# Two Transformer branches on eight cores: from 512-token passes with plain products to 1024-token tiles with seven products per 2x2 block

### What does this kernel compute?

```python
xn = layernorm(x)                                  # x: (4, 4096, 1024)
# branch 1, a gated recurrence along the sequence
g    = sigmoid(xn @ W_mag.T + b_mag) * 5           # 1024 -> 1024
phi  = random_phases * position * 0.01
mr   = cumsum(g * xn * cos(phi)) / sqrt(cumsum(g) + 1e-8)
mi   = cumsum(g * xn * sin(phi)) / sqrt(cumsum(g) + 1e-8)
pq   = phi + xn @ W_q.T + b_q                      # 1024 -> 1024
rr, ri = mr * cos(pq) + mi * sin(pq), mi * cos(pq) - mr * sin(pq)
ctx  = layernorm(concat[xn * cos(phi), xn * sin(phi), rr, ri]) * ln_g + ln_b   # 4096 wide
a    = gelu(ctx @ W1.T + b1) @ W2.T + b2           # 4096 -> 2048 -> 1024
# branch 2, gated and feed-forward
h = silu((xn @ w1.T) * s1) * ((xn @ w2.T) * s2)    # 1024 -> 4096, twice
h = gelu((h @ h1.T) * h1s)                         # 4096 -> 4096
h = gelu((h @ h2.T) * h2s)                         # 4096 -> 4096
f = (h @ w3.T) * s3                                # 4096 -> 1024
out = x + xn + a + f
```

### What was edited?

The program is written anew. A core works on two tiles of 1024 tokens (two halves of 512 each). The gated products of tile 0 come first, and the work that came ahead of the first pass is cut into small jobs, which the engines take up at fixed places ("hooks", two per unit) between the products of the large stages; that goes for the statistics, the sums over the first half, the recurrence and the layer norm of the context. Q, sigmoid, context and other intermediates go through DRAM.

In the stages h1, h2, w3, w1 and w2 the weight matrix and the activations are taken as 2x2 blocks, and a unit (one output row pair by both token halves) is computed by seven block products instead of eight (Strassen's scheme in Winograd's form): four sums of weight quadrants and five sums of products per unit on VectorE, and four sums per block of activations. These stages issue 10,304 matmuls of 128x128 by 128x512 where the kernel before has 11,776; fw issues 2,048 as before, the prefix and the projections 768 as before, and the sums for layer norms 128 of that size and 256 of half of it. A stage's activations are seven forms of 16 blocks in `TA`, which is full: outputs are written to DRAM (`spill`) and read back, form by form, at the end of the stage. All weights are read in float32, now once per tile, and converted on the way into a ring of nine places of 128x2048 bfloat16. The bfloat16 copies of h1 and h2 are gone.

```diff
+TT = 1024
+C = 512
+S = 256
+NB = 8
...
+STAGES = [("fw", 0), ("sig", 0), ("sig", 1), ("h1", 0), ("proj", 0), ("h2", 0), ("proj", 1), ("w3", 0),
+          ("fw", 1), ("h1", 1), ("h2", 1), ("w3", 1), ("w1", 0), ("w2", 0), ("w1", 1), ("w2", 1)]
+N_OUT = {"h1": 16, "h2": 16, "w3": 4, "w1": 8, "w2": 4}
+N_K = {"h1": 16, "h2": 16, "w3": 16, "w1": 16, "w2": 8}
+SRC = {"h1": "fw", "h2": "spill", "w3": "spill", "w1": "ctx", "w2": "spill"}
+T_KIND = ("h1", "h2", "w1")
...
+RING = 9
...
+        n = N_OUT[kind]
+        for o in range(n):
+            u = U0[_s] + o
+            _items += [(p, u) for p in ("A11", "A21", "A22", "A12", "S1", "S2")]
+            last = o == n - 1
+            if not last:
+                _gone += [("A11", u)] + ([("A22", u - 1)] if o else []) + [("S1", u)]
+                _gone += ([("S2", u - 1)] if o else []) + [("A12", u), ("A21", u)]
+            else:
+                _gone += [("A11", u), ("A22", u - 1), ("S1", u), ("A21", u), ("S2", u - 1), ("A12", u),
+                          ("A22", u), ("S2", u)]
...
+_h = hooks_of(("h2", 0)) + hooks_of(("w3", 0)) + hooks_of(("fw", 1), 2) + hooks_of(("h1", 1))
+_h += hooks_of(("h2", 1)) + hooks_of(("w3", 1)) + hooks_of(("w1", 0)) + hooks_of(("w2", 0))
+_seq = []
+for t in range(2):
+    for n in range(16 * t, 16 * t + 16):
+        _seq += [[("mida", n)], [("midb", n)], [("midc", n)]]
+        if n % 16 == 8:
+            _seq[-2] += [("midstat", 2 * t)]
+    _seq += [[], [("midstat", 2 * t + 1)], []]
+    _seq += [[("norm", t, j)] for j in range(16)] + [[("normlast", t)]]
+for hk, steps in zip(_h, _seq):
+    JOBS[hk] += steps
...
+    TA = sbt("ta", [128, 7 * 16 * C], BF16)
+    WR = sbt("wr", [128, RING * 2048], BF16)
+    SC = sbt("sc", [128, 5 * C], F32)
+    STG = sbt("stg", [128, 14 * C], BF16)
+    ATT = sbt("att", [128, 8704], F32)
...
+        def slot_load(s, i):
+            nxt = next_seven(s)
+            sync.wait_ge(p_m[PROD_OF[i]], U0[s] + N_OUT[s[0]])
+            if SRC[nxt[0]] == "ctx":
+                sync.dma_start(out=ta(i, 0, 16), in_=slot_dram(ctxt_d, nxt[1], i, 16)).then_inc(ld_t[i], 16)
+            else:
+                n = N_OUT[s[0]] - 2
+                sync.dma_start(out=ta(i, 0, n), in_=slot_dram(spill_d, spill_half(s), i, n)).then_inc(ld_t[i], 16)
+        def slot_copy(s, i):
+            n = N_OUT[s[0]]
+            sync.dma_start(out=ta(i, n - 2), in_=stg((U0[s] + n - 2) % 2, i)).then_inc(ld_s[i], 16)
+        def spill(s, o):
+            u = U0[s] + o
+            sync.wait_ge(v_tf, TU[u] + 1)
+            sync.dma_start(out=seven_dram(spill_d, spill_half(s), o, 1),
+                           in_=ap(STG, (u % 2) * 7 * C, [[STGP, 128], [C, 7], [1, C]])).then_inc(st_tf[u % 2], 16)
...
+                n = 128 * N_K[kind]
+                for o in range(N_OUT[kind]):
+                    u = U0[s] + o
+                    for part, quad in (("A11", 0), ("A21", 2), ("A22", 3), ("A12", 1)):
+                        load((part, u), wt_d[kind], 4 * o + quad, n)
...
+            def product(name_m, u, bank, item, i, start):
+                for k in range(nk):
+                    if u == U0[s]:
+                        operand(i, k)
+                    ins = tensor.matmul(psum[bank][:, 0:C], ring_w(item, k), ta(i, k),
+                                        start=(start and k == 0), stop=(k == nk - 1),
+                                        skip_group_check=not start)
+                ins.then_inc(p_m[name_m], 1)
...
+            def m7(u):
+                tensor.wait_ge(v_s3, u + 1)
+                tensor.wait_ge(v_u2, u + 1)
+                product("m7", u, banks(u)[1], ("A21", u), 6, False)
+            def m4(u):
+                tensor.wait_ge(v_u3, u + 1)
+                product("m4", u, banks(u)[1], ("A22", u), 2, False)
...
+            for o in range(n):
+                u = U0[s] + o
+                m1(u)
+                m6(u)
+                if o:
+                    m4(u - 1)
+                m5(u)
+                hook(s, o, 0)
+                if o < n - 1:
+                    if o:
+                        m3(u - 1)
+                    m2(u)
+                    m7(u)
+                    hook(s, o, 1)
+                else:
+                    m7(u)
+                    m3(u - 1)
+                    m2(u)
+                    hook(s, o, 1)
+                    m4(u)
+                    m3(u)
...
+        def mida(n):
+            b = n % 8
+            vector.wait_ge(ld_mg[n % 2], 16 * (n // 2 + 1))
+            n1 = tick(vector.tensor_tensor_scan(out=aw(M_ACC), data0=ab(m_g(n)), data1=ab(m_g(n)),
+                                                initial=vec("ca", b), op0=ALU.add, op1=ALU.bypass))
+            vector.wait_ge(ld_mq, 16 * (n + 1))
+            if n:
+                vector.wait_ge(a_qs, n)
+            turns(aw(M_Q), aw(M_E)).then_inc(v_mph, 1)
+            after(n1)
+            vector.tensor_copy(out=vec("ca", b), in_=aw(M_ACC + C - 1, 1)).then_inc(v_acc, 1)
...
+            def s1_s2(u, w):
+                a11, a21, a22 = ("A11", u), ("A21", u), ("A22", u)
+                vector.wait_ge(ld_w[PLACE[a21]], LANDED[a21])
+                vector.wait_ge(ld_w[PLACE[a22]], LANDED[a22])
+                left(vector, ("S1", u))
+                vector.tensor_tensor(out=ring_all(("S1", u), w), in0=ring_all(a21, w), in1=ring_all(a22, w),
+                                     op=ALU.add).then_inc(v_s1, 1)
+                vector.wait_ge(ld_w[PLACE[a11]], LANDED[a11])
+                left(vector, ("S2", u))
+                vector.wait_ge(v_s1, u + 1)
+                vector.tensor_tensor(out=ring_all(("S2", u), w), in0=ring_all(("S1", u), w), in1=ring_all(a11, w),
+                                     op=ALU.subtract).then_inc(v_s2, 1)
...
+            def s3(u):
+                a11, a21, w = ("A11", u), ("A21", u), 128 * nk
+                vector.tensor_tensor(out=ring_all(a21, w), in0=ring_all(a11, w), in1=ring_all(a21, w),
+                                     op=ALU.subtract).then_inc(v_s3, 1)
...
+            def u2(u):
+                vector.wait_ge(p_m["m6"], u + 1)
+                vector.wait_ge(a_s1, u + 1)
+                vector.tensor_tensor(out=u2b(u), in0=psum[banks(u)[1]][:, 0:C], in1=s1b(u), op=ALU.add
+                                     ).then_inc(v_u2, 1)
...
+            def c21(u):
+                vector.wait_ge(p_m["m4"], u + 1)
+                bank = psum[banks(u)[1]][:, 0:C]
+                vector.tensor_tensor(out=bank, in0=bank, in1=s1b(u), op=ALU.add).then_inc(v_c21, 1)
...
+                n1 = tick(vector.tensor_tensor(out=f[3], in0=f[6], in1=f[0], op=ALU.subtract))
+                vector.wait_ge(ev_c22, TU[u] + 1)
+                n2 = tick(vector.tensor_tensor(out=f[6], in0=f[4], in1=f[6], op=ALU.subtract))
+                after(n1)
+                n1 = tick(vector.tensor_tensor(out=f[1], in0=f[4], in1=f[3], op=ALU.subtract))
+                vector.wait_ge(ev_c21, TU[u] + 1)
+                after(max(n1, n2))
+                vector.tensor_tensor(out=f[2], in0=f[5], in1=f[1], op=ALU.subtract).then_inc(v_tf, 1)
...
+            for o in range(n):
+                u = U0[s] + o
+                if o:
+                    u3(u - 1)
+                    c22(u - 1)
+                s3(u)
+                u2(u)
+                s4(u)
+                if o:
+                    c21(u - 1)
+                hook(s, o, 0)
+                if o < n - 1:
+                    if o:
+                        c12(u - 1)
+                    s1_s2(u + 1, 128 * nk)
+                    if o:
+                        forms(u - 1)
+                    c11(u)
+                    hook(s, o, 1)
+                else:
+                    u3(u)
+                    c22(u)
+                    c12(u - 1)
+                    if follow:
+                        s1_s2(u + 1, 128 * N_K[follow[0]])
+                    forms(u - 1)
+                    c11(u)
+                    hook(s, o, 1)
+                    c21(u)
+                    c12(u)
+                    forms(u)
+        vector.memset(ONES, 1.0 / 1024).then_inc(v_const, 1)
+        vector.memset(vec("eps"), LN_EPS).then_inc(v_const, 1)
```

More of the change, by code:

```diff
@@ new lines @@
+VCOL = {}
+NVEC = 0
+for _nm, _w in VEC:
+    VCOL[_nm] = NVEC
+    NVEC += _w
+EXTRA = [("rpt", 8), ("bqt", 8), ("eps", 1), ("hpi", 1), ("cs", 8), ("cr", 8), ("ca", 8), ("dcos", 40),
+         ("dsin", 40), ("tmp", 32), ("ones", 64)]
+_c = NVEC
+for _nm, _w in EXTRA:
+    VCOL[_nm] = _c
+    _c += _w
+NCST = _c
+STAGES = [("fw", 0), ("sig", 0), ("sig", 1), ("h1", 0), ("proj", 0), ("h2", 0), ("proj", 1), ("w3", 0),
+          ("fw", 1), ("h1", 1), ("h2", 1), ("w3", 1), ("w1", 0), ("w2", 0), ("w1", 1), ("w2", 1)]
@@ new lines, in right_after @@
+def right_after(s):
+    i = STAGES.index(s) + 1
+    return STAGES[i] if i < len(STAGES) else None
+LT_N, LS_N = {}, {}
+_lt = _ls = 0
+for _s in SEVEN:
+    if SRC[_s[0]] != "fw":
+        _lt += 1
```

(220 more changed lines are left out.)

1962 lines of the change are left out of this document (1166 added, 796 removed).

### Where does the old version spend its time?

How to read it: one execution, slowest core, us unless ns; L and a number is a source line. 1 busy time by engine, 2 the same in 40 slices (tenths; PEclk the granted TensorE clock), 3 DMA queues, 4 the chain that set the end, 5 groups by cost and what they waited for, 6 DMA issues and landing times.

```text
span 4823.7 us, 44181 instructions; the slowest of 8 cores (4788.9 to 4823.7 us)
## 1 busy us (share of the span) xinstructions
PE 3465.9 (72%) x15504; PEld 1531.6 (32%) x15504; DVE 1620.8 (34%) x3773; ACT 918.4 (19%) x1243; POOL 399.5 (8%) x756
## 2 busy tenths in 40 slices
PE   3342001112887999978889998887999978899993
PEld 3220000001333444333334443333444433344441
DVE  2364557781012442250234515202344061100003
ACT  2111001220012332201133311011333200111000
POOL 0001000000021000001200000011000000200000
PEclk9996555556998999999999999998999999999997
DMA  2248991998675444476844445767444376844443
GB/s 76 79 116 100 111 116 22 118 110 115 110 118 129 149 149 157 111 136 122 127 136 154 150 151 96 153 111 123 151 155 149 122 133 128 132 148 149 150 147 74
DMA packets 125684, 600.72 MB, mean 125 GB/s; under 512 B 15867, under 2 KB 15900, under 8 KB 78364
## 3 DMA queue, kind: packets, MB, share of 16 engines
q0 software_dynamic: 108288, 545.31, 54.4%
q1 hardware_dynamic: 17180, 52.60, 3.2%
HBM read 866.29 MB, written 75.50 MB: 195 GB/s over the span
## 4 chain that ended last, share of the span: by engine, by line
PE 56%; DMA 21%; DVE 12%; issue 6%; another core or an unknown queue 2%; ACT 2%; DVEq 1%; SPq 0%; POOLq 0%; ACTq 0%; POOL 0%
PE ps L419 53%; DMA wstage<-w_t 10%; DMA wstage<-fw_t 6%; DMA xo<-pos_p 2%; DMA wstage<-wmag_t 1%; DMA wstage<-wq_t 1%; PE ps L477 1%; DMA xo<-x_fm 1%; PE ps L432 1%; ACT big L554 1%; DVE big L751 1%; DVE big L755 1%; DVE big L749 1%; DVE xo L714 1%
## 5 line engine op out<-in xcount | busy, mean ns | idle before, releaser
L419 PE MATMUL ps<-big,wstage 128*128 128x512 bf16 x12032 | 2688.5, 386 | 379.4 <-DMA wstage<-w_t 286.4
L419 PEld LDWEIGHTS ps<-big,wstage 128*128 128x128 bf16 x12032 | 1183.5, 99 | 1884.9 <-issue 539.2
L419 PE MATMUL ps<-xn_hi,wstage 128*128 128x512 bf16 x2560 | 591.2, 387 | 553.2 <-DMA wstage<-wmag_t 311.6
L419 PEld LDWEIGHTS ps<-xn_hi,wstage 128*128 128x128 bf16 x2560 | 244.1, 99 | 900.8 <-issue 646.0
L922 DVE SCALAR_TENSOR_TENSOR big<-ps,svv_s,big 128x512 bf16<-128x512 f32 x128 | 96.1, 751 | 982.4 <-PE ps L419 982.4
L661 ACT ACTIVATE big<-ps,svv_h2s 128x512 bf16<-128x512 f32 x128 | 88.0, 687 | 622.5 <-PE ps L419 622.2
L937 DVE SCALAR_TENSOR_TENSOR obuf<-ps,svv_s,obuf 128x512 f32<-128x512 f32 x32 | 24.0, 750 | 542.5 <-PE ps L419 542.5
L360 POOL DMA_DIRECT2D wstage<-w_t x128 | 67.7, 529 | 1342.8 <-PE ps L419 1323.6
L657 ACT ACTIVATE big<-ps,svv_h1s 128x512 bf16<-128x512 f32 x128 | 88.0, 687 | 469.9 <-PE ps L419 469.3
L360 POOL DMA_DIRECT2D wstage<-fw_t x256 | 135.3, 529 | 395.1 <-PE ps L419 384.6
L646 ACT ACTIVATE big<-ps,svv_s 128x512 f32<-128x512 f32 x128 | 88.0, 687 | 415.5 <-PE ps L419 415.5
(11 more groups left out here) (135 smaller groups left out, 2255.4 us busy)
## 6 DMA issues: line engine op xcount, KB each, us to landing
wstage<-h1b POOLq DMA_DIRECT2D x128, 1024.0 KB, 5.1
wstage<-h2b POOLq DMA_DIRECT2D x128, 1024.0 KB, 5.2
wstage<-w_t POOLq DMA_DIRECT2D x96, 1024.0 KB, 8.9
wstage<-fw_t POOLq DMA_DIRECT2D x256, 256.0 KB, 5.0
h1b<-h_t POOLq DMA_DIRECT2D x32, 1024.0 KB, 159.3
h2b<-h_t POOLq DMA_DIRECT2D x32, 1024.0 KB, 165.7
xo<-x_fm SPq DMA_DIRECT2D x48, 512.0 KB, 4.9
xo<-xp_fm SPq DMA_DIRECT2D x32, 512.0 KB, 3.3
```

What stands on the lines that cost most here:

```text
L419: ins = tensor.matmul(psum[bank][:, 0:M], wchunk(woff + k * 128), mov(k), start=(k == 0), stop=(k == K - 1))
```

### How long did it take before?

| what | before |
|---|---|
| median of three runs | 4811.36 us (4804.61 to 4827.44) |
| profiled execution | 4825.58 us |
| its span | 4823.7 us on the slowest core (4788.9 to 4823.7) |
| TensorE matmul busy | 3465.9 us (72%), 15504 instructions |
| VectorE busy | 1620.8 us (34%), 3773 instructions |
| ScalarE busy | 918.4 us (19%), 1243 instructions |
| software DMA queue | 545.31 MB, 54.4% of 16 engines' span |
| granted TensorE clock | 0.893 to 0.899 on the eight cores |
| chain of waits | PE at L419 53%; DMA wstage<-w_t 10%; DMA wstage<-fw_t 6% |

### Faster or slower?

Run time went down by 30.9%.

The changed kernel takes 3324.51 us (median of ten runs, 3313.81 to 3528.8) where the kernel before takes 4821.14 us (median of ten runs, 4804.61 to 5255.24): a ratio of 0.6906 (95% interval 0.6891 to 0.6920). The forecast was 3,260 us, in a range of 3,080 to 3,520.

A forecast was written before the change was run, and what follows sets the result against it. The prediction took TensorE's matmul pace as the bound: 2,889 us of matmuls plus 40 for the start, 150 at stage ends, 100 from VectorE and 80 for crowded transfers and the tail gave 3,260 us, range 3,080 to 3,520.

The forecast's parts named there:

- A matmul costs 0.216 us, 13,376 of them 2,889 us: TensorE over the whole kernel: 13,120 large matmuls, 128 for sums and 256 half-size, at 0.216 us, give 2,889 us.
- The saved products are worth their full time: Large products: 1,472 dropped, only the remaining matmuls counted at 0.216 us each, with waits as separate terms.
- The first wait for weights of w1 begins at 1,175 us: Kernel before: TensorE's first w1 weight wait starts only at 1174.57 us, after much VectorE, DMA and halved-clock time.
- 40 us until the first products: Start of the changed kernel: an estimated 40 us added until the first products run.
- 150 us at the ends of stages: Stage ends: reading back 12.8 MB leaves about 20 us uncovered, eight times, less where projections lie between; 150 us.
- the 180 assumed: Read-back at stage ends: perhaps 180 GB/s, half of about 360 as weights take the rest; 71 us for 12.8 MB.
- The 49 us: Stage ends: some 14 block products cover 49 us of the 71 us read-back.
- 100 us from VectorE, up to 21.6 of 24.2 us per unit: Units: VectorE's sums, forms and two recurrence steps fill up to 21.6 of 24.2 us, in fixed order; 100 us added.
- 80 us for crowded transfers and the tail: Crowded DMA stretches and tail: engines busy with converted weights and plain traffic but not quite the bound; 80 us added.
- The way to a slower kernel: VectorE's sums and TensorE's products wait in turn instead of overlapping: 2,889 plus about 1,960 gives 4,850 us; slower 0.02.

### Why was the prediction right, and which step of it was short?

The main cause of the gain is that the work which stood ahead of the passes no longer keeps TensorE waiting: of 1,491 us of span, 1,045 come from the stretch before the first stage (1,165 us before, 37 after, less the matmuls in it), 318 from 1,472 fewer matmuls, and 128 from fewer or shorter waits elsewhere.

Part of the 1,045 us is overlap, part is that the work itself became shorter. With the same program and all side work gathered where TensorE stands still, the kernel took 4,087 and 4,093 us, 766 us more. This shows that the new program lives on hiding that work. It also shows that hiding is not all: even so the kernel was 731 us faster than the one before, and fewer products explain at most 318 of them. Nor are the 766 us the overlap's share of the gain, as 706 us of the standing time are the recurrence and the norm of the context, which the kernel before already hid in three of four passes. What it did not hide comes, at the new program's speed, to 223 us for statistics of 12 of 16 chunks, phase tables and first-half sums, and about 177 us (an estimate, a quarter of 706) for the recurrence of the first pass: some 400 of the 1,045 us by this estimate. The other 640 or so is shorter work, and that is read from the traces alone. Up to the end of the first-half sums the old program took 825 us; it reduced phases in nine instructions on every block and used 128-token chunks. Its first w1 product waited another 120 us for weights that stood in the queue behind the float32-to-bfloat16 copy of h2.

No run separates the weight traffic, read once per tile of 1024 and not once per 512 tokens (250 MB in the software queue, before 545), from the rest. Beyond that first wait the kernel before waited 166 us for the weights of w1, w2 and w3 and 54 for those of fw. In the changed kernel such waits are not in TensorE's list under their own name, and waits for weight sums (38 us), for other sums and for the read-back have taken their place.

Point by point:

- *A matmul costs 0.216 us, 13,376 of them 2,889 us.* Right: 320 matmuls in a row took 69.08 us, and h1 with no recurrence beside it took 387 us for 1,792. The Trainium skill has the same pace (TensorE: Matmul & The Clock Gate, "Step-by-step: what each phase is for": a gap of about 216 ns for 512 columns). The trace agrees.
- *The saved products are worth their full time.* The forecast counted them so, with the waits in terms of their own. With one of the seven products done twice, all sums kept, the kernel took 214 us more and not 318: a third of what a product's absence saves is given back, in waits for one of VectorE's sums (8.2 us with eight, 48.0 with seven) and in less time for transfers. The scheme as a whole against eight plain products, without these sums and with four blocks to read back for seven, was not run.
- *The first wait for weights of w1 begins at 1,175 us in the kernel before.* Misread, with no effect on the sum: that row is the second such wait. The first began at 1,045 us and lasted 120.
- *40 us until the first products.* Right: 36.6 us.
- *150 us at the ends of stages, from 71 us of reading under 49 us of cover, less where projections lie between.* The mechanism was right, and this is the term that was too small: with the read-back cut to one block per form 209 us went (some 30 of them also go when the recurrence goes, see below). Putting the small copies ahead of one read in the queue, at the same volume, gave 3,317 us, 8 us less and within the scatter, so it is mostly volume and not order. The rate was not the error. At the end of h1 of tile 1 the plain queue moved 10.25 MB in 45 us, 228 GB/s and more than the 180 assumed. The cover was: form 0 is free after the first product of the last unit, its first 14 blocks are needed eight products later (28 us) and the next block after 31 us. In that time four more forms and the small copies compete with it and with the weights; the copy that TensorE needed landed 29 us too late. The 49 us counted products up to the last form instead. And the two places with a projection between cost more, not less: 45 and 47 us by the gaps, where the forecast had less than 20 each. There the sigmoids write to the staging buffer, which is only free once the same copies have left it, and the phases go through four buffers to DRAM before the next weight sums may start. With nothing beside them the plain ends were close to the forecast: without the recurrence h2, w3 and the first w1 of tile 1 took 25 or 26 us more than their pace.
- *100 us from VectorE, up to 21.6 of 24.2 us per unit.* Too high in load and about right in cost. A weight sum took 1.22 us and not up to 1.67, and VectorE was busy for 270 of 417 us in h1 of tile 1. The waits of TensorE that VectorE ended come to 107 us in the trace, 38 of them for weight sums, which wait for weights themselves. Without the recurrence and the norm the kernel took 151 us less, 123 of them waits. Both VectorE's order and the DMA engines (share 0.97 in w3 and the first w1) are in this number; no run parts them. In these two stages the chain of waits runs through the stores of the normed context (36.8 and 36.6 us the longest).
- *80 us for crowded transfers and the tail.* Not measured. Taking off the other terms, 3,324.5 - 2,889 - 37 - 209 - 123, leaves 67 us, but at least 31 us are counted in both removals: in w3 and the first w1 of tile 1, 116 us over their pace, the short read-back took 83 and the missing recurrence 64. So it is 98 us or more.

The forecast was 64 us low, and the term that was clearly too small is the stage ends (150 for 209), above all the two with a projection, some 50 us more than forecast. The other terms interact and do not add up to the rest, so that the total came within 2% is partly luck. The way to a slower kernel, VectorE and TensorE in turns, did not come: they were busy for 1,847 and 2,965 us of a 3,333 us span.

### What carries over to other kernels?

Before counting what a scheme saves in matmuls, look for time in which TensorE has none: here 1,045 of 1,491 us came from there, and the 1,472 products dropped, an eighth of those in the stages concerned, were worth only 214 at the margin. To learn what hiding gave, gather the side work where nothing runs beside it, but compare with what the kernel before already hid. A stage whose operands fill the on-chip memory pays at its end, and the cover for reading them back is counted form by form, from a form's last use to its next full use, and not as a sum over all. A product taken away near the limits of the other engines is worth less than its time: put it back (doing one twice is enough) to see how much.

### What did the runs show of the hardware that was not expected?

At the end of h1 of tile 1 the DMA engines were fully busy (share 1.02) at 284 GB/s, while in the kernel before the stretch from 450 to 700 us, almost only float32-to-bfloat16 copies between DRAM tensors, had a share of 1.00 at 111 GB/s. The queues at the end of h1:

```profile
q1 hardware_dynamic: 2117, 10.25, 66.0%
q0 software_dynamic: 697, 2.53, 35.6%
```

The converting queue carried a fifth of the bytes and took a third of the engines' time: 2.53 MB at 35.6% of 45 us is 158 GB/s of bfloat16, 10.25 MB at 66.0% is 345 GB/s for the plain one. Counted at the float32 side, 15.3 MB passed in 45 us, 340 GB/s; some 0.9 MB of them are copies within the on-chip memory, without which it is 320. The Trainium skill (DMA: Bandwidth & Descriptors, "Specifications") puts the limit of the memory for one core at about 358 GB/s; the mean of this stretch comes near it and does not pass it.
